# A transformer block on one core: the attention product of a head pair over four key tiles in one visit, and row sums stored in the order of the ctx columns

### Which function is being tuned?

```python
q_c = hidden_size @ Wq_c.T + bq_c
q = (q_c @ Wq_up.T + bq_up).reshape(b, s, NH, Q_HEAD).transpose(0, 2, 1, 3)
...
scores = jnp.einsum('bhqd,bhkd->bhqk', q, k) / np.sqrt(Q_HEAD)
attn = jax.nn.softmax(scores, axis=-1)
o = jnp.einsum('bhqk,bhkv->bhqv', attn, v)
out = jnp.einsum('bhsv,Hv->bsH', o, Wo) + bo
```

### What was edited?

TensorE no longer multiplies one key tile in each of parts 5, 6, 7 and 1. All four key tiles of pair n-1 are multiplied in part 6 of step n, behind that part's transposes. The DRAM tensor for the inverse row sums is laid out (s, t, p) in place of (s, p, t), so that a load gives them in the order of ctx's columns (t, p): the store now writes single floats with a stride, where it wrote runs of four, and `normalise` reads all its operands in order instead of `inv_sum` with a stride of four floats.

```diff
--- before.py
+++ after.py
@@ -149,7 +149,7 @@
     with ExitStack() as ctx:
         m = layout(nc)
         banks = ctx.enter_context(nc.psum_tensor("banks", [P, 8, 512], F32))
-        inv_row = nc.dram_tensor("inv_row", (2, 2, P, TB), F32, kind="Internal").ap()
+        inv_row = nc.dram_tensor("inv_row", (2, 2, TB, P), F32, kind="Internal").ap()
         c_rows = nc.dram_tensor("c_rows", (P, B, TB, C), F32, kind="Internal").ap()
         dq = nc.dram_tensor("dq", (P, QCOLS), F32, kind="Internal").ap()
 
@@ -290,15 +290,16 @@
             def store_inv(n, u):
 
                 sp.wait_ge(rcp_done, n + 1)
-                sp.dma_start(inv_row[u].rearrange("s p t -> p s t"),
-                             m["rinv"][:, u, :].rearrange("p (s t) -> p s t", s=2)).then_inc(inv_stored[u], 16)
+                with nc.allow_non_contiguous_dma(reason="turns 4 KB of row sums"):
+                    sp.dma_start(inv_row[u].rearrange("s t p -> p s t"),
+                                 m["rinv"][:, u, :].rearrange("p (s t) -> p s t", s=2)).then_inc(inv_stored[u], 16)
 
             def load_inv(n, u):
 
                 sp.wait_ge(inv_stored[u], 8 * (n - u) + 16)
                 for s in range(2):
                     sp.dma_start(m["inv_sum"][s * C:(s + 1) * C, u, :],
-                                 inv_row[u, s].rearrange("p t -> (p t)").partition_broadcast(C)).then_inc(inv_loaded[u], 16)
+                                 inv_row[u, s].rearrange("t p -> (t p)").partition_broadcast(C)).then_inc(inv_loaded[u], 16)
 
             def step(n, u, first=False, last=False):
                 begun = not (first and u == 0)
@@ -512,14 +513,11 @@
                     tok = bass.ds((n // PAIRS) * S, S)
                     three(bank(t), (m["qe_hi"][:, s, t * P:(t + 1) * P], m["qe_lo"][:, s, t * P:(t + 1) * P]),
                           (m["kv_hi"][:, tok], m["kv_lo"][:, tok])).then_inc(score_psum, 1)
-                    if tau == 1 and not (isinstance(n, int) and n < 2):
-                        attend(n - 2, u, TB - 1)
-                    if tau >= 6 and not first:
-                        attend(n - 1, 1 - u, tau - 5)
                     if not (first and tau < 4):
                         transposes(k - 4, (tau + 4) % 8)
-                    if tau == 5 and not first:
-                        attend(n - 1, 1 - u, 0)
+                    if tau == 6 and not first:
+                        for j in range(TB):
+                            attend(n - 1, 1 - u, j)
                     if tau == 0:
                         queries(n, 1, u)
                     if tau == 3 and not (isinstance(n, int) and n < 2):
@@ -548,7 +546,6 @@
             step(NP - 1, 1, last=True)
             for tau in range(4, 8):
                 transposes(8 * (NP - 1) + tau, tau)
-            attend(NP - 2, 0, TB - 1)
             turn_weights(0, 0)
             turn_weights(0, 1)
             pe.wait_ge(probt_done, 8 * NP - 1)
@@ -1050,9 +1047,7 @@
 
                 dve.wait_ge(ctx_psum, n + 1)
                 dve.wait_ge(inv_loaded[u], 16 * (n - u) + 32)
-                dve.tensor_tensor(m["ctx"][:, u, :].rearrange("p (t q) -> p t q", t=TB),
-                                  bank(7).rearrange("p (t q) -> p t q", t=TB),
-                                  m["inv_sum"][:, u, :].rearrange("p (q t) -> p t q", t=TB), ALU.mult).then_inc(ctx_done, 1)
+                dve.tensor_tensor(m["ctx"][:, u, :], bank(7), m["inv_sum"][:, u, :], ALU.mult).then_inc(ctx_done, 1)
 
             def add_output(n, product):
 
```

### Where does the old version spend its time?

The page is one execution under the profiler, slowest core; times in us unless marked ns, Lnnn a source line. Parts: engine busy times, 40 slices in busy tenths (PEclk is TensorE's granted clock), DMA queues, the critical chain, the costliest instruction groups (busy, mean ns, idle before and its releaser), DMA issues.

```text
span 1608.1 us, 30011 instructions
## 1 busy us (share of the span) xinstructions
PE 1571.4 (98%) x7604; PEld 1067.8 (66%) x7604; DVE 1229.5 (76%) x3035; ACT 855.8 (53%) x1930; POOL 487.6 (30%) x598
## 2 busy tenths in 40 slices
PE   7999999999999999999999999999979999999997
PEld 6866656656666666666566566666647887888886
DVE  6898998888988988988989988889884543444413
ACT  3456666666666666666666666666643331222211
POOL 0154444444443443444444444444410000000000
PEclk9999999999999999999999999999999999999999
DMA  7232222212222222222212222222232301010000
GB/s 232 85 102 64 87 69 63 92 62 67 89 62 74 82 62 73 82 62 80 75 62 92 64 64 91 62 69 87 89 91 74 82 22 53 1 52 0 26 1 26
DMA packets 107920, 111.52 MB, mean 69 GB/s; under 512 B 36720, under 2 KB 79856, under 8 KB 107888
## 3 DMA queue, kind: packets, MB, share of 16 engines
q1 hardware_dynamic: 107600, 110.32, 22.4%
q10 hardware_dynamic: 288, 0.79, 0.2%
HBM read 63.81 MB, written 13.63 MB: 48 GB/s over the span
## 4 chain that ended last, share of the span: by engine, by line
PE 95%; DVE 3%; issue 1%; ACT 1%; DMA 0%; DVEq 0%; SPq 0%; ACTq 0%
PE banks L470 16%; PE banks L371 16%; PE banks L456 15%; PE banks L373 15%; PE banks L372 15%; PE banks L479 3%; PE banks L448 2%; PE banks L445 2%; PE banks L449 2%; PE banks L447 2%; PE banks L446 2%; PE banks L392 1%; PE banks L491 1%; PE banks L501 1%; PE banks L382 1%
## 5 line engine op out<-in xcount | busy, mean ns | idle before, releaser
L725 ACT ACTIVATE prob_t<-banks 128x512 f32<-128x512 f32 x512 | 307.3, 601 | 272.2 <-PE banks L456 265.4
L841 POOL TENSOR_TENSOR w_neg<-below,w_neg 128x256 f32<-128x256 f32 x396 | 350.1, 884 | 324.5 <-DVE below L916 319.4
L1152 DVE TENSOR_REDUCE negmax<-banks 128x1 f32<-128x512 f32 x512 | 348.4, 681 | 90.7 <-PE banks L373 90.7
L744 ACT ACTIVATE prob<-banks,negmax 128x512 f32<-128x512 f32 x512 | 354.4, 692 | 115.4 <-DVE negmax L1152 115.3
L456 PEld LDWEIGHTS banks<-ident,prob 128*128 128x128 f32 x2048 | 238.7, 140 | 199.3 <-ACT prob L744 100.7
L456 PE MATMUL banks<-ident,prob 128*128 128x128 f32 x2048 | 317.0, 277 | 2.1 <-ACT prob_t L725 2.0
L470 PE MATMUL banks<-prob_t,c_now 128*64 128x512 f32 x1024 | 275.5, 616 | 3.8
L371 PE MATMUL banks<-kv_lo,qe_hi 128*128 (+1 forms) x512 | 243.4, 475 | 2.0 <-DVE qe_lo L874 1.9
L373 PE MATMUL banks<-kv_hi,qe_hi 128*128 (+1 forms) x512 | 202.6, 396 | 0.0
L372 PE MATMUL banks<-kv_hi,qe_lo 128*128 (+1 forms) x512 | 201.2, 393 | 0.0
L920 DVE TENSOR_TENSOR w_pos<-w_pos,above 128x256 f32<-128x256 f32 x462 | 190.7, 413 | 2.3
(11 more groups left out here) (123 smaller groups left out, 2213.2 us busy)
## 6 DMA issues: line engine op xcount, KB each, us to landing
m_now<-m_all SPq DMA_DIRECT2D x64, 512.0 KB, 3.0
inv_sum<-inv_row SPq DMA_DIRECT2D x128, 128.0 KB, 3.0
w_in<-w_ffn_dram SPq DMA_DIRECT2D x66, 128.0 KB, 2.7
dq<-w_out SPq DMA_DIRECT2D x66, 128.0 KB, 2.5
c_now<-c_rows SPq DMA_DIRECT2D x64, 128.0 KB, 2.4
dq_in<-dq SPq DMA_DIRECT2D x22, 256.0 KB, 2.8
wn_in<-wq_nope_dram SPq DMA_DIRECT2D x16, 256.0 KB, 2.7
wv_now<-wv_upT_dram SPq DMA_DIRECT2D x64, 64.0 KB, 2.0
```

Source lines behind the costliest of these rows:

```text
L725: act.activation(m["prob_t"][:, u, s, :, t * P:(t + 1) * P], bank(4 + tau % 2).rearrange("p (j q) -> p j q", j=TB), ACT.Copy).then_inc(pro ...
L744: act.activation(m["prob"][:, tau, :], bank(tau % 4), ACT.Exp, bias=m["negmax"][:, tau:tau + 1], accum_out=m["rowsum"][:, u, tau:tau + 1]) ...
L841: pool.tensor_tensor(m["w_neg"][:, :], m["below"][:, i, :], m["minus1"][:, :] if i == 0 else m["w_neg"][:, :], ALU.add).then_inc(pool_step, 1)
L1152: dve.tensor_reduce(m["negmax"][:, tau:tau + 1], bank(tau % 4), AX_X, ALU.max, negate=True).then_inc(max_done, 1)
```

### How fast was the old version?

| | |
|---|---|
| time, median of 3 | 1613.69 us (1612.18 to 1616.01) |
| span of the profiled execution | 1608.1 us |
| TensorE busy (matmul) | 1571.4 us, 98% |
| VectorE busy | 1229.5 us, 76% |
| ScalarE busy | 855.8 us, 53% |
| GpSimd busy | 487.6 us, 30% |
| chain that ended last | PE 95%, DVE 3% |

### What did the forecast say?

TensorE, busy 17.04 us of each 17.10 us attention step, sets the pace; merging visits saves 0.76 to 0.9 us a step, 48 to 57 us over 63 steps, nearly all kept: 1560 us, 3.3% faster, within 1547 to 1584.

### Faster or slower?

Run time went up by 4.4%.

The changed kernel takes 1680.87 us (median of 4, 1672.57 to 1695.98) beside 1612.93 us for the kernel before: 4.4% slower, ratio 1.0439 with a 95% interval of 1.0399 to 1.0479. The prediction was 1560 us, 3.3% faster.

The account below looks back on a forecast made before the run.

Parts of the forecast that it names:

- the store in pieces of four bytes: Store of the inverse row sums: lands later, but its reader comes a whole step behind, so off the path; no size given.
- the saving of the merged visit: TensorE's ctx product: one visit of 3.58 us replaces four of 1.01 us, saving 0.76 to 0.9 us in a step.
- a lead of 0.10 us: TensorE before a one-tile ctx visit: starts 0.33 us after the score matmul, where transposes start 0.23 us after theirs.
- VectorE under the burst: Attention loop, some 4.8 us without scores at key tile 6: queued VectorE work keeps nearly all of the saving.
- VectorE starves: In the burst; its late query split stops TensorE at the next scores over 0.9 us a step: 1625 us; slower 0.04.
- the product without stride: VectorE's scaling of ctx by the inverse sums: gets shorter, helping keep nearly all of the saving; no size given.

### Why was the prediction wrong?

**What made the kernel slower.** The main cause is the store of the row sums in 1024 pieces of 4 bytes, together with the place of the wait for it. The store went from 2.0 us to about 12.4 us. SyncE's queue, which issues the DMAs, does so in order and waits for that store ahead of issuing the load of the next weight chunk; VectorE computes the next inverse sums behind the maximum over that chunk. So store, loads of the sums, chunk load, chunk maximum and the next inverse sums form a loop: 0.23 us to the store's issue, 12.42 to that of the sums' loads, 1.95 to that of the chunk's load, 2.84 to the maximum and 0.55 to the next inverse sums. That is 17.99 us, the step of the changed kernel, against 17.08 before. Such pieces add up to the step in any kernel; here none of them holds idle room, since the maximum comes 2.84 us behind the issue of a load that takes 2.8 us, where the kernel before had 11.5 us for a load of 2.7. Four runs bear it out: with the chunk's load moved ahead of the wait, and the slow store kept, the kernel took 1589 us in place of 1681; with the store cut to 512 pieces of 8 bytes, 1555 us; with the old layout of the sums and the merged visit, 1579 us; and the old kernel with nothing but the new layout was slower too, 1648 against 1609 us.

**The step that failed.** The prediction said that the store in pieces of four bytes lands later, but that its reader comes a whole step behind, so that it is off the path. Inside the loop the reader of the sums does come that late; only behind the last step, where nothing hides the store, did it wait, 8.3 us in all. The fault was to look only at that reader and to give the store's duration no number: what stood behind the wait in the same queue was the weight chunk, which has nothing to do with the sums. The kernel before showed the room. Its chunk load was issued at 709.46 us and lands in 2.7, and the maximum over that chunk came at 721.19, 9.0 us later. With everything in the loop but the store at 5.57 us (0.23 + 1.95 + 2.84 + 0.55), a step of 16.2 us lets the store take up to 10.6 us and the old step of 17.08 up to 11.5. The store of 12.4 us is over both, and that excess is the slowdown of a step.

The Trainium skill, "DMA: Bandwidth & Descriptors", "Anatomy of one DMA", fits a fixed cost of about 2.0 us plus bytes over bandwidth for DMAs from GpSimd, and says that most of the fixed part is the confirmation of the write. By that fit a store of 4 KB takes 2.0 us, an estimate in which the number of pieces has no part. The 2.0 us of the 16-byte pieces agree, and the 12.4 us of the same 4 KB in 4-byte pieces do not; the measurement decides. The same page of the Trainium skill, "Specifications", says that below 512 B the DMA engine does a read-modify-write; all three layouts are below, and no run here tells whether that is what the smallest pieces pay for.

**What held: the saving of the merged visit.** The prediction priced it at 0.76 to 0.9 us in a step, 48 to 57 us in all, from 1.01 us and a lead of 0.10 us for each small visit and 3.58 us for the large one. With the visit merged and neither slow store nor strided product (a kernel that does the same work but scales each ctx column by another query's sum), a step went from 17.08 to 16.17 us, 0.91 us, and the kernel from 1612.8 to 1551.9 us (ratio 0.9624, 0.959 to 0.9658). Both are just above the estimate, and the predicted 1560 us is near what the kernel takes once the loop is gone.

**What held in part: VectorE under the burst.** The prediction took it that VectorE keeps pace with a step 0.85 us shorter. It named as the way to a slowdown that VectorE starves while TensorE makes the large visit, a burst of 3.58 us without scores, and that its split of the queries then comes late. The burst did not make the kernel slower, since the merged visit with the old layout ran 1.8% faster. But VectorE had no room to spare: with the product that reads the sums at a stride of four floats (1.07 us in place of 0.68) the query split came late and TensorE waited for it in each step, 16.56 us against 16.17, and the kernel took 1578.8 us instead of 1551.9. With the sums in pairs of floats, whose product is as fast, it took 1555.3 us. So the product without stride, which the prediction mentioned and gave no price, is worth some 23 to 27 us once the visit is merged, and it is what the slow store was paid for.

**What the slow store costs besides.** With the chunk's load ahead of the wait and the 4-byte store kept, the kernel was still 34 us slower than with 8-byte pieces. In part of the run the load of the query bias, issued just ahead of a 4-byte store, took up to 9.5 us to land where its median is 2.7, and TensorE waited for it. Some 7 us come behind the loop, where the last store of the sums is waited for in full. In the changed kernel a bias load was as late only once (13.2 us, in the third step); the others in the loop landed within 3.5 us. Why a load that close ahead of such a store lands late was not isolated.

### What carries over to other kernels?

When a DMA gets slower, its own reader is the smaller question: list what the issuing queue does behind the wait for it, follow each of those to its user, and see whether the chain comes back to the DMA's own source. If it does, the sum of its pieces, each without idle room, is a lower bound of the step, and the slack that the old trace shows says how much longer the DMA may take. Price a change of layout by the length of its contiguous pieces, and try the layout between: pairs of floats gave both the fast product and a store that fits.

### What did the hardware show?

- A store of 4 KB from 128 partitions to DRAM landed in 2.0 us as 256 pieces of 16 bytes (2.6 us beside the merged visit), in 4.3 us as 512 of 8, and in 12.0 to 12.4 us as 1024 of 4. Behind the loop the store of 1024 pieces took 9.1 to 9.6 us; around the one of 9.6 us the DMA engines were busy for 8% of 10 us. From 8 bytes to 4 costs far more than from 16 to 8.
- In the kernel with the chunk's load ahead of the wait, a load of 1 KB that had such a store issued more than 2.1 us behind it landed within 2.7 us, and one with the store closer behind took up to 9.5 us.
- VectorE's product of a PSUM bank with 512 floats of SBUF took 684 ns with the floats in order, 684 ns with a stride of two floats (8 bytes), and 1087 ns with a stride of four (16 bytes). The Trainium skill, "SBUF — State Buffer", "Door 1: The DMA port swizzle", tells of lines of 16 bytes of which at least two reads in a row have to hit the same one for full rate; the three measured times agree. The same note of the Trainium skill gives 4 fp32 as how far a stride is free; at a stride of four floats the product took 1087 ns for 684, and the measurement decides.
